# Giving two PSUM regions a bank each, by moving the gather weights from PSUM to SBUF, in a deformable-convolution kernel

## The chip, the cores and the metric

One Trainium2 chip, one core of it. The metric is the device time of one execution in microseconds (us); the time before is the median of three runs. All arithmetic is in float32.

## The reference

The input is `x` of shape (8, 32, 80, 80). Three deformable 3x3 convolutions follow each other, each with a group normalization of one channel per group (a mean and variance over each image's channel) where the code below says `_gn`. Each computes an offset map with an ordinary 3x3 convolution, samples its input at nine displaced points per pixel with bilinear weights, and multiplies the samples by a 3x3 kernel.

```python
def deform(x, offset, mask, weight):          # L0 without mask, C1 and C2 with sigmoid masks
    py, px = row + ky + off_y, col + kx + off_x        # nine taps per pixel
    for dy in (0, 1):
        for dx in (0, 1):                               # four corners
            iy, ix = floor(py) + dy, floor(px) + dx
            w = (1 - |py - iy|) * (1 - |px - ix|), 0 outside the image
            acc += w * x[iy, ix]                        # a gather
    return einsum('bckhw,ock->bohw', acc * mask, weight)

x = x + relu(batchnorm(deform(_gn(x), conv3x3(_gn(x)))))                     # L0
y = _gn(x)
h = gelu(batchnorm(deform(y, conv3x3(y))))                                   # C1
x = x + gelu(batchnorm(deform(h, conv3x3(h))) + y)                           # C2
```

## The kernel before

The eight images are worked as four pairs. There are three ways to get the samples of a group of pixels.

**Gathered tiles** (kind `g`, 16 x 16 pixels of both images of a pair, 4 units b = 0..3 of 128 pixels by 9 taps). GpSimd issues 36 indirect DMAs for a tile, 9 for each unit (`gather_tile`, L842): each reads 128 indices from `IDX` in SBUF and brings for each of 128 pixels a row of 4 corners x 32 channels from a table in HBM into `G`. There are 84 such tiles in C1 and 52 in C2, 136 in all, so 4896 indirect DMAs. VectorE then runs for each unit `scale` (L1927, `G` times the 144 corner weights of the tile, `WEIGHTS[q]`, broadcast over the channels), `halve` (L1934, adds two halves of `G`) and `sum_up` (L1941, `SUM` from `G`). `G` has room for one tile: GpSimd may gather unit b of the next tile when unit b of this one has been summed. The weights come from `weigh` (L1816 and L1826, the second multiplies by the mask); three buffers of them lie in one PSUM bank, `W4`.

**Dense windows** (kind `d`, L0): fixed windows of the image come in through the SP queue, VectorE multiplies them by nine weights (L2094, three operations for each PE group), TensorE sums them (L1060).

**Strips and half strips** (kinds `s` in C2 and `c` in C1): TensorE makes tap rows into PSUM (L1205, L1083), VectorE weights them from PSUM into SBUF (L1920, L2027), TensorE reduces them (L1214, L1093).

The order of the work is written out by hand, and every engine walks the same schedule. Up to 555 us there are dense windows only. Then `mix` takes gathered and dense steps by turns; a step `f` is a gathered tile with a half strip woven in (`consume_both`, 32 such steps). From about 4710 us on it is C2: for each pair 12 rounds (`round_`), each of which interleaves one strip with one gathered tile, and one lone gathered tile at the end. So 80 of the 136 gathered tiles are interleaved with strips and 56 are worked alone.

Each step also prepares a later tile: TensorE convolves for its offsets (L1012, 36 matmuls for a pair of halves; strips add L1016, half strips L1018) into `OFFC`, ScalarE copies them out (L1374), TensorE turns them (L970) into `OFFT`, and VectorE and ScalarE read `OFFT` for indices and masks. `OFFC` and `OFFT` are the two halves of one PSUM bank, `OFF`. So a convolution waits until the readers of the previous `OFFT` are done, `convolve_within` and `convolve_after_tile` have these waits.

```python
OFF = ps("OFF", [128, 512])
OFFC, OFFT = OFF[:, 0:256], OFF[:, 256:512]
W4 = ps("W4", [128, 512])
```

Of the kernel before, what the change touches and what calls it, by code (L numbers as in the profile page):

```python
# [19 lines left out]
CORNERS = 4  # L20
# [7 lines left out]
IDXS = UNITS * TAPS  # L28
# [7 lines left out]
GBUF = 3  # L36
TAPB = 3
PREP = 13
# [33 lines left out]
def build_program(nc, x, w_off, b_off, w_dcn, par, ident_d, base_y_d, base_x_d, bbase_d, out):  # L72
# [10 lines left out]
    with ctx:  # L83
# [13 lines left out]
        G = sb("G", [128, UNITS, TAPS, ROW])  # L97
        SUM = sb("SUM", [128, 2, TAPS, C])
        IDX = sb("IDX", [128, GBUF, IDXS], u32)
        FMAX = sb("FMAX", [128, IDXS * 2])  # L100
        FLAG = sb("FLAG", [1, 1], i32)
        CHK = sb("CHK", [128, 2])
# [6 lines left out]
        GT = SIDE3[:, 6 * IDXS:8 * IDXS].rearrange("p (n two) -> p n two", two=2)  # L109
        SIDES_C2 = SIDE3[:, 0:4 * IDXS].rearrange("p (n two s) -> p n two s", two=2, s=2)  # L110
        GT_C2 = SIDE3[:, 0:2 * IDXS].rearrange("p (n two) -> p n two", two=2)
        FLAT = sb("FLAT", [128, IDXS])
        OFFS = sb("OFFS", [128, 2, 128])
        SAMP = sb("SAMP", [TPG * C, 2, GROUPS, 128])
# [75 lines left out]
        GN2 = sb("GN2", [P, HALVES])  # L190

        BTP = [ps(f"BTP{i}", [128, 512]) for i in range(2)]
        OFF = ps("OFF", [128, 512])
        OFFC, OFFT = OFF[:, 0:256], OFF[:, 256:512]
        W4 = ps("W4", [128, 512])
        WEIGHTS = [W4[:, i * IDXS * CORNERS:(i + 1) * IDXS * CORNERS].rearrange("p (n s) -> p n s", s=CORNERS) for i in range(GBUF)]
        RED = [ps(f"RED{i}", [128, 512]) for i in range(2)]
        OUT = [ps(f"OUT{i}", [128, 512]) for i in range(2)]

# [78 lines left out]
        main = Pipe("")  # L278
# [600 lines left out]
        def _(pe):  # L879
            class on:  # L880
# [92 lines left out]
                        last = nc.tensor.transpose(OFFT[:, tt * m_out:(tt + 1) * m_out], OFFS[0:m_out, tt, :], IDENT[0:m_out, 0:m_out])  # L973
                    last.then_inc(seg.z.off_tr, 1)

                def convolve_within(seg, t, q, n, md, masks):
                    pe.wait_ge(seg.z.off_evac, n)
                    if seg.kind == "s":
                        pe.wait_ge(seg.z.mask_ready, masks)
                    else:  # L980
                        pe.wait_ge(seg.z.prep_v, PREP * (n - 1) + 1)
                    on.convolve_halves(seg, t, q, n, md)

                def convolve_after_tile(seg, t, q, n, md, tile_prep):
                    pe.wait_ge(seg.z.off_evac, n)
                    pe.wait_ge(main.prep_v, PREP * (n - 1) + 2)
                    pe.wait_ge(main.mask_ready, tile_prep[4] + 1)
                    on.convolve_halves(seg, t, q, n, md)

                def convolve_halves(seg, t, q, n, md):  # L990
                    z, s = seg.z, seg.s
                    if s == C2:
                        pe.wait_ge(c2_loaded, 16 * IMG)
                    if seg.kind == "c":
                        pe.wait_ge(const1_ready, 2)
                    m_out = 2 * NO[s]
                    cols = slice(seg.p % 2 * m_out, seg.p % 2 * m_out + m_out)
                    strip = seg.kind in "cs"
                    for k in range(TAPS):
                        for tt in range(2):  # L1000
                            out_ = OFFC[64 * tt:64 * tt + m_out, 0:128]
                            if strip:
                                at = (strip_row(seg, t) + 2 * tt + k // 3) * PW + k % 3
                                out_ = out_.rearrange("p (r c) -> p r c", c=SCOLS)
                                in_ = PAD[seg.src][:, at:at + 2 * PW].rearrange("p (r c) -> p r c", c=PW)[:, :, 0:SCOLS]
                            elif seg.kind == "d":
                                at = t * 256 + tt * 128 + (k // 3) * PW + k % 3
                                in_ = PAD[seg.src][:, at:at + 128]
                            else:
                                out_ = out_.rearrange("p (r c) -> p r c", c=TC)  # L1010
                                in_ = padded(seg.src, rect(tile(seg, t)) + (k // 3) * PW + k % 3)[:, :, tt * TC:(tt + 1) * TC]
                            last = nc.tensor.matmul(out_, WOFF[s][:, k, cols], in_, start=(k == 0), stop=(k == TAPS - 1 and not strip))  # L1012
                    for tt in range(2):
                        out_ = OFFC[64 * tt:64 * tt + m_out, 0:128]
                        if seg.kind == "s":
                            last = nc.tensor.matmul(out_, ROWS[0], PXP[0:1, 0:128], start=False, stop=True)  # L1016
                        if seg.kind == "c":
                            last = nc.tensor.matmul(out_, COLUMN1[:, 128:128 + m_out], COLUMN1[:, 0:128], start=False, stop=True)  # L1018
                    last.then_inc(z.off_conv, 1)

                def project_images(step, tt):
                    seg = step.seg
# [97 lines left out]
                def consume_both(step, half):  # L1120
                    for e in tb_evac:
                        pe.wait_ge(e, step.built)
                    for side, e in enumerate(xt1_evac):
                        pe.wait_ge(e, column_evacs(half.seg.p, side))
                    tiles = [(b, 0, step.po, b // 2) for b in range(UNITS)]
                    halves = [(im, 1, half.po, 0) for im in range(2)]
                    on.taps_half(half, 0, 0)
                    if step.prep:
                        on.convolve(*step.prep)
                    on.taps_half(half, 0, 1)  # L1130
                    on.reduce_half(half, 0, 0)
                    if step.prep:
                        on.turn_offsets(*step.prep)
                    on.taps_half(half, 0, 2)
                    on.turn_unit(step, 0)
                    on.reduce_half(half, 0, 1)
                    on.taps_half(half, 1, 0)
                    on.reduce_half(half, 0, 2)
                    on.project_units(step, tiles[0:1], 3)
                    on.turn_unit(step, 1)  # L1140
                    on.taps_half(half, 1, 1)
                    on.reduce_half(half, 1, 0)
                    on.project_units(step, [tiles[1], halves[0]], 5)
                    on.taps_half(half, 1, 2)
                    if half.prep:
                        on.convolve_after_tile(*half.prep, step.prep)
                    on.turn_unit(step, 2)
                    on.reduce_half(half, 1, 1)
                    on.project_units(step, tiles[2:3], 6)
                    on.turn_unit(step, 3)  # L1150
                    on.reduce_half(half, 1, 2)
                    if half.prep:
                        on.turn_offsets(*half.prep)
                    on.project_units(step, tiles[3:4], 7)
                    on.project_units(step, halves[1:2], 8)

# [84 lines left out]
                def round_(now, before, sprep, gprep, closes):  # L1241
                    masks = min(now.g.first + now.k + 2, GSEG[-1].first + len(REST))
                    for e in tb_evac:
                        pe.wait_ge(e, now.built)
                    for e in xt_evac:
                        pe.wait_ge(e, 5 * now.pairs)
                    with pe.Fori(0, 1):
                        for b in range(UNITS):
                            last, lb = (now, b - 1) if b else (before, UNITS - 1)
                            on.taps_of(now, b, 0)  # L1250
                            if last:
                                on.turn_sums(last, lb)
                                on.reduce(last, lb, 2)
                            if sprep and b == 1:
                                on.turn_offsets(*sprep)
                            if gprep and b == 3:
                                on.turn_offsets(*gprep)
                            on.taps_of(now, b, 1)
                            on.reduce(now, b, 0)
                            if sprep and b == 0:  # L1260
                                on.convolve_within(*sprep, masks)
                            if gprep and b == 2:
                                on.convolve_within(*gprep, masks)
                            on.taps_of(now, b, 2)
                            if last:
                                on.project_both(last, lb)
                            on.reduce(now, b, 1)
                        if closes:
                            on.turn_sums(now, UNITS - 1)
                            on.reduce(now, UNITS - 1, 2)  # L1270
                            on.project_both(now, UNITS - 1)
# [918 lines left out]
```

## Time and profile before

| | |
|---|---|
| median of three runs | 7131.98 us (7129.71 to 7132.74) |
| the profiled execution | 7121.95 us, its span 7120.1 us |
| TensorE busy (matmuls) | 82% of the span |
| GpSimd busy | 69%, none of it gathers before 555 us |
| VectorE busy | 67% |
| ScalarE busy | 30% |
| mean granted TensorE clock | 0.87 of full speed |

Busy shares are of the whole span. GpSimd's busy time counts the execution of an indirect DMA instruction only, not the 0.30 us between one and the next. The idle time that the profile puts down to "issue" is time in which the engine waited for nothing that the profile shows.

### The profile page before, as it was taken

The page shows a single profiled execution, that of the slowest core. Times are in us where ns is not written, and L with a number is a line of the kernel's source. Part 1 is how long each engine was busy: PE and PEld are TensorE (multiplying, and loading weights), DVE is VectorE, ACT ScalarE, POOL GpSimd, SP SyncE. Part 2 cuts the span into 40 slices and gives each one's busy share as a digit, 9 for nine tenths or more (in the row PEclk, how much of TensorE's full clock was granted, in tenths as well). Part 3 has the DMA queues.
Part 4 walks back from the last instruction along what each step waited for, and adds up shares of the span by engine and source line. Part 5 has one row for each costly group of instructions (what it writes and reads, how often), then busy time and mean ns, then how long its engine had stood idle before and what let it go on. Part 6 is the DMA issues. An engine that isn't in the chain of part 4 may idle for free. (4 is left out here: it accounts for less than half of the span.)

```text
span 7120.1 us, 123281 instructions
## 1 busy us (share of the span) xinstructions
PE 5822.1 (82%) x46325; PEld 4668.0 (66%) x46325; DVE 4798.3 (67%) x11223; ACT 2151.9 (30%) x3327; POOL 4936.6 (69%) x4909
## 2 busy tenths in 40 slices
PE   6985666664788887787887788879999998998996
PEld 6874555553566775566775565557777776776775
DVE  7885666665677775677875455546767776676665
ACT  1222222212222222222222222224444443443442
POOL 0006777776777776777776777767777777777776
PEclk9996777776888898888997788889999999998998
DMA  4322323232333332333332222223323333333332
GB/s 144 101 86 94 96 91 98 92 96 96 94 98 99 102 102 80 95 98 103 104 102 71 76 82 69 67 88 90 91 78 105 89 91 92 94 89 81 91 86 74
DMA packets 366225, 653.49 MB, mean 92 GB/s; under 512 B 113896, under 2 KB 272488, under 8 KB 357736
## 3 DMA queue, kind: packets, MB, share of 16 engines
q0 software_dynamic: 156672, 321.18, 16.1%
q1 hardware_dynamic: 209000, 324.67, 14.6%
q8 instruction: 380, 6.23, 0.4%
q14 instruction: 173, 1.42, 0.1%
HBM read 599.42 MB, written 46.07 MB: 91 GB/s over the span
## 5 line engine op out<-in xcount | busy, mean ns | idle before, releaser
L842 POOL DMA_INDIRECT G<-table,IDX x4896 | 4922.5, 1005 | 2137.5 <-issue 1989.0
L2094 DVE TENSOR_TENSOR ARENA<-ARENA 128x288 f32<-128x288 f32 x3744 | 1439.4, 449 | 240.1 <-PE RED L1060 216.0
L1060 PE MATMUL RED<-IDENT,ARENA 128*96 128x128 f32 x11232 | 1407.6, 287 | 213.1 <-DVE ARENA L2094 212.6
L1060 PEld LDWEIGHTS RED<-IDENT,ARENA 128*96 128x96 f32 x11232 | 1306.8, 133 | 297.7 <-issue 283.4
L1400 ACT ACTIVATE SAMP<-RED 96x384 f32<-96x384 f32 x1024 | 498.9, 487 | 3178.8 <-PE RED L1060 1314.6
L1927 DVE TENSOR_TENSOR G<-G,W 128x1152 f32<-128x1152 f32 x544 | 733.0, 1347 | 638.3 <-DMA G<-table,IDX 636.3
L1012 PE MATMUL OFF<-PAD,ARENA 128*54 128x128 f32 (+1 forms) x10944 | 793.9, 307 | 27.2 <-ACT PAD L1306 15.4
L1012 PEld LDWEIGHTS OFF<-PAD,ARENA 128*54 128x54 f32 (+1 forms) x10944 | 711.7, 141 | 129.7 <-issue 106.6
L1205 PE MATMUL BTP<-PAD,ARENA 80*128 x2304 | 748.1, 448 | 58.5 <-issue 26.8
L1045 PE MATMUL RED<-IDENT,SUM 128*96 128x128 f32 x672 | 159.4, 362 | 565.6 <-DVE SUM L1941 565.6
L1205 PEld LDWEIGHTS BTP<-PAD,ARENA 80*128 80x128 f32 x2304 | 398.7, 193 | 184.4 <-issue 94.0
L1214 PE MATMUL RED<-IDENT,ARENA 128*96 128x128 f32 x3840 | 499.3, 278 | 0.0
L1045 PEld LDWEIGHTS RED<-IDENT,SUM 128*96 128x96 f32 x672 | 81.4, 156 | 623.0 <-DVE SUM L1941 576.0
L1214 PEld LDWEIGHTS RED<-IDENT,ARENA 128*96 128x96 f32 x3840 | 425.1, 128 | 83.5 <-DVE PAD L1920 24.6
L1083 PE MATMUL BTP<-X 80*128 80x480 f32 x768 | 382.1, 623 | 86.8 <-ACT X L1344 43.5
L1205 PE MATMUL OUT<-PAD,ARENA 80*128 x1152 | 420.9, 448 | 0.0
L1934 DVE TENSOR_TENSOR G<-G 128x576 f32<-128x576 f32 x544 | 410.2, 754 | 7.7
L1030 PE MATMUL OUT<-SAMP,WDCN 96*32 96x128 f32 x3840 | 315.5, 307 | 92.1 <-ACT SAMP L1400 92.1
L1374 ACT ACTIVATE OFFS<-OFF,BOFF 54x128 f32<-54x128 f32 (+1 forms) x512 | 185.1, 362 | 503.3 <-PE OFF L1012 331.0
L2027 DVE TENSOR_TENSOR ARENA<-BTP,X 128x480 f32<-128x480 f32 x288 | 187.6, 651 | 220.1 <-PE BTP L1083 220.1
L1030 PEld LDWEIGHTS OUT<-SAMP,WDCN 96*32 96x32 f32 x3840 | 209.0, 121 | 180.5 <-ACT SAMP L1400 138.7
L1205 PEld LDWEIGHTS OUT<-PAD,ARENA 80*128 80x128 f32 x1152 | 225.1, 195 | 95.4 <-issue 6.8
(206 smaller groups left out, 6768.4 us busy)
## 6 DMA issues: line engine op xcount, KB each, us to landing
ARENA<-wtab SPq DMA_DIRECT2D x208, 800.0 KB
G<-table,IDX POOLq DMA_INDIRECT x4896
ARENA<-xo SPq DMA_DIRECT2D x96, 720.0 KB
table<-TB SPq DMA_DIRECT2D x64, 384.0 KB, 2.7
X<-xo SPq DMA_DIRECT2D x64, 360.0 KB
X<-x SPq DMA_DIRECT2D x2, 3200.0 KB, 22.5
out<-X SPq DMA_DIRECT2D x20, 320.0 KB
wtab<-TB SPq DMA_DIRECT2D x16, 384.0 KB, 2.8
```

The source lines that it names most:

```text
L842: pool.indirect_dma_start(G[:, b, k, :], None, tables[seg.table], bass.IndirectOffsetOnAxis(ap=IDX[:, q, b * TAPS + k:b * TAPS + k + 1], a ...
L1012: last = nc.tensor.matmul(out_, WOFF[s][:, k, cols], in_, start=(k == 0), stop=(k == TAPS - 1 and not strip))
L1030: last = nc.tensor.matmul(out_slot(seg, step.po)[at:at + C, tt * 128:(tt + 1) * 128], WDCN[:, seg.s, gr, :], SAMP[:, im, gr, :], start=(gr ...
L1045: last = nc.tensor.transpose(RED[b % 2][0:TPG * C, gr * 128:(gr + 1) * 128], SUM[:, b % 2, TPG * gr:TPG * (gr + 1), :].rearrange("p k c -> ...
L1060: last = nc.tensor.matmul(RED[b % 2][0:TPG * C, gr * 128:(gr + 1) * 128], PROD[gr][:, sft, :], IDENT[:, :], start=(sft == 0), stop=(sft == ...
L1083: nc.tensor.matmul(TAP[c % TAPB][:, 0:TAPW1], TX1[p][im][:, k, :], XT1[p][:, im, row:row + WY1, :].rearrange("p w c -> p (w c)"), start=Tr ...
L1205: nc.tensor.matmul(TAP[c % TAPB][:, 0:TAPW], TXB[tt][:, im, k, :], XT[:, bass.ds(bases[k] + (im * H + row) * C, TAPW)], start=True, stop=T ...
L1214: last = nc.tensor.matmul(RED[1][0:TPG * C, gr * 128:(gr + 1) * 128], PRODS[gr][:, w, :], IDENT[:, :], start=(w == 0), stop=(w == WY - 1), ...
L1400: nc.scalar.activation(SAMP[:, x], RED[x][0:TPG * C, 0:GROUPS * 128].rearrange("p (g n) -> p g n", g=GROUPS), ACT.Copy).then_inc(z.samp_re ...
L1927: nc.vector.tensor_tensor(out=slots, in0=slots, in1=WEIGHTS[q][:, b * TAPS:(b + 1) * TAPS, :].rearrange("p k s -> p (k s)").unsqueeze(2).t ...
L1934: nc.vector.tensor_tensor(out=g[:, :, 0:2 * C], in0=g[:, :, 0:2 * C], in1=g[:, :, 2 * C:], op=ALU.add).then_inc(z.halved, 1)
L2094: last = nc.vector.tensor_tensor(out=PROD[gr][:, :, j * C:(j + 1) * C].rearrange("p (dy dx) c -> p dy dx c", dy=3), in0=win[:, gr:gr + 3, ...
```

## The change

`OFFC` and `OFFT` become PSUM tensors of a bank each. To make room, the gather weights leave PSUM: buffers 0 and 1 are a new SBUF tensor, and buffer 2, which only C2 uses, lies in the upper half of the scratch tensor `SIDES`. With a bank each, a convolution no longer waits for the readers of `OFFT`; these waits move to the turning, which is what overwrites `OFFT`. In `consume_both` the convolution for the next half strip also moves ahead of the third group of taps of the second image. The same number of instructions of every kind remains.

```diff
@@ buffers
+        W4 = sb("W4", [128, 2, IDXS, CORNERS])
+        WEIGHTS = [W4[:, 0], W4[:, 1], SIDE3[:, 4 * IDXS:8 * IDXS].rearrange("p (n s) -> p n s", s=CORNERS)]
-        OFF = ps("OFF", [128, 512])
-        OFFC, OFFT = OFF[:, 0:256], OFF[:, 256:512]
-        W4 = ps("W4", [128, 512])
-        WEIGHTS = [W4[:, i * IDXS * CORNERS:(i + 1) * IDXS * CORNERS].rearrange("p (n s) -> p n s", s=CORNERS) for i in range(GBUF)]
+        OFFC = ps("OFFC", [128, 512])
+        OFFT = ps("OFFT", [128, 512])
@@ TensorE
-                def convolve_within(seg, t, q, n, md, masks):
+                def convolve_within(seg, t, q, n, md):
                     pe.wait_ge(seg.z.off_evac, n)
-                    if seg.kind == "s":
-                        pe.wait_ge(seg.z.mask_ready, masks)
-                    else:
-                        pe.wait_ge(seg.z.prep_v, PREP * (n - 1) + 1)
-                    on.convolve_halves(seg, t, q, n, md)
-
-                def convolve_after_tile(seg, t, q, n, md, tile_prep):
-                    pe.wait_ge(seg.z.off_evac, n)
-                    pe.wait_ge(main.prep_v, PREP * (n - 1) + 2)
-                    pe.wait_ge(main.mask_ready, tile_prep[4] + 1)
                     on.convolve_halves(seg, t, q, n, md)
+                def turn_within(seg, t, q, n, md, masks):
+                    if masks is None:
+                        pe.wait_ge(seg.z.prep_v, PREP * n)
+                    elif seg.kind == "s":
+                        pe.wait_ge(seg.z.mask_ready, masks)
+                    else:
+                        pe.wait_ge(seg.z.prep_v, PREP * (n - 1) + 1)
+                    on.turn_offsets(seg, t, q, n, md)
+
+                def turn_after_tile(seg, t, q, n, md, tile_prep):
+                    pe.wait_ge(main.prep_v, PREP * (n - 1) + 2)
+                    pe.wait_ge(main.mask_ready, tile_prep[4] + 1)
+                    on.turn_offsets(seg, t, q, n, md)
@@ TensorE, consume_both
                     on.project_units(step, [tiles[1], halves[0]], 5)
+                    if half.prep:
+                        on.convolve_within(*half.prep)
                     on.taps_half(half, 1, 2)
-                    if half.prep:
-                        on.convolve_after_tile(*half.prep, step.prep)
...
                     if half.prep:
-                        on.turn_offsets(*half.prep)
+                        on.turn_after_tile(*half.prep, step.prep)
@@ TensorE, round_
-                                on.turn_offsets(*sprep)
+                                on.turn_within(*sprep, masks)
...
-                                on.turn_offsets(*gprep)
+                                on.turn_within(*gprep, masks)
...
-                                on.convolve_within(*sprep, masks)
+                                on.convolve_within(*sprep)
...
-                                on.convolve_within(*gprep, masks)
+                                on.convolve_within(*gprep)
```

## Rows read from the trace of the kernel before

**Rows 1.** Groups by line and form: busy us, mean ns of one, idle before and releaser

```profile
L842 POOL DMA_INDIRECT G<-table,IDX x4896 | 4922.5, 1005 | 2137.5 <-issue 1989.0 <-DVE SUM L1941 148.5
L1927 DVE TENSOR_TENSOR G<-G,W 128x1152 f32<-128x1152 f32 x544 | 733.0, 1347 | 638.3 <-DMA G<-table,IDX 636.3
...
L1934 DVE TENSOR_TENSOR G<-G 128x576 f32<-128x576 f32 x544 | 410.2, 754 | 7.7
...
L1941 DVE TENSOR_TENSOR SUM<-G 128x288 f32<-128x288 f32 x544 | 246.8, 454 | 7.8
...
L1920 DVE TENSOR_TENSOR ARENA<-BTP,PAD 128x320 f32<-128x320 f32 x384 | 181.1, 490 | 130.1 <-PE BTP L1205 119.0 <-PE RED L1214 9.7
...
L1826 DVE TENSOR_TENSOR W<-W,MASK 128x144 f32<-128x144 f32 x136 | 43.0, 316 | 116.4 <-ACT MASK L1387 113.5
```

**Rows 2.** Instructions on tile G: gathers' ns min/median/max, first and last start

```profile
L842 POOL DMA_INDIRECT G<-table,IDX x4896: 938/945/4458, 555.7 to 7102.1; - x196
```

**Rows 3.** Waits of GpSimd, whole span: us in total, times, longest us

```profile
POOL G L842 <- issue: 1989.0, 4846, 512.6
POOL G L842 <- DVE SUM L1941: 148.5, 50, 29.3
```

**Rows 4.** Waits of GpSimd, from 5210 us to the end

```profile
POOL G L842 <- DVE SUM L1941: 4.3, 14, 0.3
```

**Rows 5.** Chain that ended last, longest pieces: start us, us, what

```profile
5862.77 2.19 PE OFF L1012 x36
5933.66 1.37 POOL G L842
```

**Rows 6.** Timeline of GpSimd from 5240 us: start us, us

```profile
5241.60 0.94 POOL L842 DMA_INDIRECT G<-table,IDX  x1 [0.30 <-issue]
5242.85 0.94 POOL L842 DMA_INDIRECT G<-table,IDX  x1 [0.30 <-issue]
5244.09 1.44 POOL L842 DMA_INDIRECT G<-table,IDX  x1 [0.30 <-issue]
```

**Rows 7.** Timeline of VectorE from 5240 us, an interleaved tile

```profile
5240.81 1.34 DVE L1927 TENSOR_TENSOR G<-G,W 128x1152 f32<-128x1152 f32 x1
5242.55 0.96 DVE L1920 TENSOR_TENSOR ARENA<-BTP,ARENA 128x320 f32<-128x320 f32 x2 [0.39 <-PE BTP L1205]
...
5243.96 0.75 DVE L1934 TENSOR_TENSOR G<-G 128x576 f32<-128x576 f32 x1
```

**Rows 8.** Timelines of GpSimd and VectorE from 611 us: a broadcast operand

```profile
611.99 1.15 POOL L842 DMA_INDIRECT G<-table,IDX  x1 [0.30 <-issue]
...
611.50 0.83 DVE L2094 TENSOR_TENSOR ARENA<-ARENA 128x288 f32<-128x288 f32 x2
```

**Rows 9.** Windows by stretch, tile G alone: length, DVE and POOL busy (x), clock, DMA

```profile
4700.00:7110.00 2410.00, 529.23 (x624) 1803.75 (x1852) 0.94 0.33 88
```

**Rows 10.** Timeline of VectorE from 603 us, a lone tile

```profile
603.23 1.35 DVE L1927 TENSOR_TENSOR G<-G,W 128x1152 f32<-128x1152 f32 x1 [8.59 <-DMA G<-table,IDX]
604.62 0.76 DVE L1934 TENSOR_TENSOR G<-G 128x576 f32<-128x576 f32 x1
605.41 0.46 DVE L1941 TENSOR_TENSOR SUM<-G 128x288 f32<-128x288 f32 x1
```

**Rows 11.** Groups by line and form: the convolution of a pair of halves

```profile
L1012 PE MATMUL OFF<-PAD,ARENA 128*54 128x128 f32 x7200 | 567.1, 324 | 25.2 <-ACT PAD L1306 15.4 <-issue 6.5 <-DVE W L1826 3.3
```

**Rows 12.** Timeline of TensorE from 4040 us, half strip's convolution in an f step

```profile
4040.73 2.19 PE L1012 MATMUL OFF<-PAD,ARENA 128*54 128x128 f32 x36
4042.85 0.43 PE L1018 MATMUL OFF<-X 2*54 2x128 f32 x4
```

**Rows 13.** Timelines of GpSimd and VectorE from 2953 us: the long case

```profile
2955.97 4.01 POOL L842 DMA_INDIRECT G<-table,IDX  x1 [0.30 <-issue]
...
2955.35 1.18 DVE L2094 TENSOR_TENSOR ARENA<-ARENA 128x288 f32<-128x288 f32 x3
```

## The prediction, written before the changed kernel was run

> **What bounds the kernel now.** I read the groups by line first. GpSimd is busy 4922.5 us with 4896 gathers [rows 1], 69% of the span, which looks like room. The view of the tile `G` and the waits of GpSimd correct this. The first gather starts at 555.7 us, the last at 7102.1 [rows 2], 6546.4 us. The idle time "issue" is 1989.0 us in 4846 gaps, one of them 512.6 us (before the first gathers) [rows 3]; the rest is 1476.4 / 4845 = 0.305 us each. Every gather therefore costs a usual 0.945 us [rows 2] and a gap of 0.30, a period of 1.245 us. Busy time and gaps, 4922.5 + 4895 x 0.305 = 6415.5 us, leave only 131 us of 6546.4 in which GpSimd stood still; its waits for `SUM` say the same, 148.5 us in 50 waits [rows 3] less 0.3 each. From 5210 us to the end it never waits longer than the ordinary gap [rows 4]. The chain that ended last confirms it for the tail: TensorE up to about 5862 us, then GpSimd's gathers [rows 5]. So what counts is what the change does to a gather. Time on TensorE counts only where GpSimd gets ahead.
>
> **What stretches a gather.** A gather usually takes 0.945 us, the mean is 1.005 [rows 1, 2]. In the timelines, the gather that starts at 5244.09 takes 1.44 us [rows 6]: it started while L1934, which reads `G` twice and hence has two inputs in SBUF, was running from 5243.96 to 5244.71 [rows 7]. The gather ends at 5245.53, 0.82 us after L1934. A gather that starts at 5241.60 beside L1927 (5240.81 to 5242.15, weights in PSUM) takes 0.94, as does one at 5242.85 beside L1920, whose first input is in PSUM [rows 6, 7]. L2094 has two inputs in SBUF, one of them a broadcast of weights: the pair from 611.50 ends at 612.33, and the gather of 611.99 ends at 613.14, 0.81 us later [rows 8]. So I read: if a VectorE instruction with two SBUF inputs is running when a gather starts, the gather waits for its end and then takes 0.82 us. The unhindered gather has 0.945 - 0.82 = 0.13 us before that point, so the price is the remaining time of the instruction less 0.13.
>
> The Trainium skill, "SBUF — State Buffer", section "Who interferes with whom", reports a probe in which a `tensor_tensor` did not stall a DMA issued from GpSimd. By that the move of the weights would cost nothing; the two stretched gathers above speak against it, and it is a rival below.
>
> **The change part by part.**
>
> *L1927 gets its second input from SBUF.* 544 instructions of 1.347 us [rows 1] join the kind that stretches. With starts of gathers every 1.245 us, each one is met at a random phase: mean price (1.347 - 0.13)^2 / (2 x 1.245) = 0.595 us, times 544 = +324 us. Bounds: 0 if nothing is held, 1.22 x 544 = +664 if every L1927 starts just before a gather. To test the formula on before: it gives L1934 0.156 and L1941 0.042 us each, 0.79 us for the four of a tile. From 4700 to 7110 us 1852 gathers took 1803.75 us [rows 9], 53.6 more than 1852 x 0.945, or 1.04 us a tile of 36. This fits, since small strip operations with two SBUF inputs share it.
>
> *Relief.* A gather held by L1927 ends 0.82 us after it, the next starts 0.82 + 0.30 = 1.12 after it. In a lone tile L1934 runs from 0.04 to 0.80 and L1941 to 1.29 after L1927's end [rows 10], so the next start falls into L1941 alone, and pays 0.04 in place of 0.198. The 56 lone tiles have 4 each: 224 x 0.158 = -35 us. In an interleaved tile L1934 runs from 1.81 to 2.56 after the end [rows 7], the second start falls at 2.37 and pays 0.06 in place of 0.156: up to 320 (80 tiles) x 0.10 = -32, but its place varies, so I take half. Together -50 (0 to -108, the whole of 544 x 0.198).
>
> *L1826* gets two SBUF inputs as well: 0.316 us [rows 1], by the same formula 0.014 x 136 = +2 us.
>
> *Duration of the VectorE instructions.* L1934 and L1941 (SBUF) give (754 - 454) / 288 = 1.04 ns per element and 154 ns fixed; L1920 and L1927 (PSUM) have 157 and 147 ns fixed [rows 1]. I expect L1927 within 10 ns of now, 5 us in all on an engine that waits 636 us for gathers: 0. The Trainium skill, "VectorE: DVE Perf Modes", section on the TRN2 errata, has the fixed part of VectorE 62 cycles lower from SBUF than from PSUM. That would be an estimated 65 ns x 544 = 35 us less VectorE time, and a sum 35 us lower at most; the rows here show no such difference.
>
> *The waits that leave the convolutions.* TensorE's idle time before L1012 is 25.2 us, of which 15.4 is the normalization's output and 3.3 weights; with "issue" at most 9.8 us could belong to these waits [rows 11]. In rounds the position of the convolution is as before. Hidden behind GpSimd's continuous gathers; 0, bounds -10 and 0. The moved waits fall on turnings, which come a quarter of a round later, when the mask and the strip's rows are done; 0. If they weren't done, `turn_within` would hold the tap rows queued behind it on TensorE, and VectorE's weighting of those.
>
> *The convolution moved in `f` steps.* It is 36 + 4 matmuls, 2.19 + 0.43 = 2.6 us [rows 12], now ahead of three tap groups that VectorE waits for. 16 half-strip convolutions less the 3 first ones make 13 moved, 13 x 2.6 = 34 us if VectorE were the bound there. GpSimd's gathers hide it: 0, bounds 0 and +34.
>
> *What GpSimd's idle time absorbs.* Of the 131 us, four waits are about 28 us or 17 us (the longest 29.3 [rows 3]), at the starts of segments, where the other engines normalize or build tables; these move along. The remaining 31 us can be used up, and some gathers of the run-up before each long wait aren't awaited by VectorE: -45 (0 to -131).
>
> **Sum:** 324 - 50 + 2 - 45 = +231 us. Made against the profiled execution, 7121.95 + 231 = 7353 us; the median of the runs shown is 10 us above that execution, so 7363, I say 7362 us. Low, with all idle time and most relief used: 7132 + 326 - 131 - 90 = 7237. High, with no relief and nothing absorbed: 7132 + 326 + 34 = 7492.
>
> **Rivals.**
> 1. *Nothing is held.* Reading the same tensor twice (`G<-G`) might be what holds a gather, and L1927 with `G` and the weights might not. The Trainium skill's probe, named above, would have it so too. Against it: L2094 with its broadcast [rows 8]. Time 7132; with the moved convolution felt in the `f` steps 7166. Chance of "no change" 0.05.
> 2. *Faster.* The ports don't matter, and a convolution that no longer waits saves its waits, 10 us: 7122. It decides only if rival 1's condition holds too and TensorE is the bound; it is so only in part of C2 [rows 5]. 0.03.
> 3. *A held gather stays held* through the whole chain L1927, L1934, L1941. For it: one gather of 4.01 us during back-to-back L2094 [rows 13], where each instruction starts before the previous one has ended (three of 449 ns in 1.18 us). Against it: between L1927 and L1934 there is a gap of 40 ns [rows 10]. In the 224 lone cases it would add 1.2 us each, 269 us: 7630. 0.08.
>
> **How the numbers follow.** My forecast has 0.84. The range is 7237 to 7492, the bounds of its unknown terms; rivals 1 to 3 lie outside with 0.16. About 0.2% (14 us) is what a measurement here can tell from no change. Slower: 0.84 + 0.08 = 0.92; same 0.05; faster 0.03.
>
> **What would show it.** Mean of a gather from 1.005 to about 1.06 us or more (+276 us of busy time, 324 - 50 + 2, over 4896). A gather that starts inside L1927 takes up to 2.16 us and ends 0.82 us after it. L1927 still takes 1.34 to 1.36 us. The waits of GpSimd for `SUM` shrink from 148.5 to about 100 us. VectorE's wait for gathers before L1927 grows from 636 us. In pair 0 of C2 the chain passes from TensorE to GpSimd. Wrong if gathers beside L1927 stay at 0.945 us, if the gathers find a phase that misses L1927 (its start is triggered by a landing, so the phase isn't free), or if held gathers outlast L1927.

## The result, and the profile after

| | before, measured beside it | after |
|---|---|---|
| median (8 runs each) | 7133.4 us (7127.7 to 7145.2) | 7322.4 us (7311.5 to 7343.6) |
| ratio | 1 | 1.0269 [1.0255, 1.0284] |
| span of the profiled execution | 7120.1 us | 7310.9 us |
| mean granted TensorE clock | 0.87 | 0.86 |

The changed kernel is slower by 2.7%. The forecast was +231 us, measured was +189.0; the profiled spans differ by 190.8. From the PE section on, its lines are numbered 4 higher: L1927 is now L1931, L1934 is L1938, L1941 is L1945, L1205 is L1209, L2094 is L2098; the convolution L1012 is L1002.

First the page: the busy time of each engine.

```profile
PE 5865.3 (80%) x46325; PEld 4691.6 (64%) x46325; DVE 4796.7 (66%) x11223; ACT 2152.1 (29%) x3327; POOL 5156.9 (71%) x4909
```

VectorE, whose operand was moved, is as busy as before (4798.3 us then). GpSimd, of which the change touches no instruction, is busy 220.3 us longer (4936.6 then). The groups by line and form say which instructions grew (busy us, mean ns | idle before):

```profile
L842 POOL DMA_INDIRECT G<-table,IDX x4896 | 5142.8, 1050 | 2108.9 <-issue 1987.8 <-DVE SUM L1945 120.8 <-DMA table<-TB 0.3
L1931 DVE TENSOR_TENSOR G<-G,W 128x1152 f32<-128x1152 f32 x476 | 648.1, 1361 | 841.1 <-DMA G<-table,IDX 838.7
L1931 DVE TENSOR_TENSOR G<-G,SIDES 128x1152 f32<-128x1152 f32 x68 | 92.4, 1359 | 98.5 <-DMA G<-table,IDX 98.5
L1938 DVE TENSOR_TENSOR G<-G 128x576 f32<-128x576 f32 x544 | 411.0, 756 | 7.7
L1002 PE MATMUL OFFC<-PAD,ARENA 128*54 128x128 f32 x7200 | 564.2, 323 | 25.2 <-ACT PAD L1310 15.4 <-issue 6.5 <-DVE W L1830 3.3
```

The same 4896 gathers take 5142.8 us instead of 4922.5 [rows 1]. The gaps called "issue" are unchanged (1987.8 against 1989.0), and GpSimd's waits for `SUM` are shorter by 27.7 us (120.8 against 148.5). 220.3 us more of gathers, less 27.7 of waits and 1.2 of "issue", are 191.4 us, within a microsecond the span's +190.8. The scaling itself takes 14 ns more than before. The convolution's idle time, 25.2 us with the same three releasers as in [rows 11], has not changed by a tenth of a microsecond: the waits that the second bank freed it from had cost nothing.

The instructions on tile `G` (ns min/median/max, first to last start) show that the usual gather is still the old one:

```profile
L842 POOL DMA_INDIRECT G<-table,IDX x4896: 940/945/4737, 553.7 to 7293.8; - x196
```

So more gathers are stretched, or by more. The window that answers to [rows 9], with nearly the same number of gathers, lets that be read in the interleaved part (length, DVE and POOL busy (x), clock, DMA share, GB/s):

```profile
4820.00:7300.00 2480.00, 533.50 (x624) 1880.57 (x1855) 0.93 0.32 86
```

1880.57 - 1855 x 0.945 = 127.6 us of stretching, against 53.6 before.

Now two places in the timelines, VectorE and GpSimd around 629 and around 603 us.

```profile
629.54 1.36 DVE L1931 TENSOR_TENSOR G<-G,W 128x1152 f32<-128x1152 f32 x1
...
603.12 1.43 DVE L1931 TENSOR_TENSOR G<-G,W 128x1152 f32<-128x1152 f32 x1 [8.57 <-DMA G<-table,IDX]
```

```profile
630.00 1.71 POOL L842 DMA_INDIRECT G<-table,IDX  x1 [0.30 <-issue]
...
603.16 0.94 POOL L842 DMA_INDIRECT G<-table,IDX  x1 [0.30 <-issue]
```

At 630.00 the gather starts inside the scaling, which ends at 630.90; the gather ends at 631.71, 0.81 us later. That is the hold that the prediction read from L1934 and L2094 [rows 6 to 8]. It is the rule over the whole trace: of the gathers that start at least 50 ns into a scaling and at least 150 ns before its end, all 361 are held and end 0.81 to 0.83 us after it. In the kernel before there are 430 such gathers beside the scaling, and 527 beside L1920 and L2027, whose first input is in PSUM; none of them is longer by even 15 ns. At 603.16 the gather starts only 40 ns after the scaling, takes the usual 0.94, and it is the scaling that takes longer, 1.43 in place of 1.36. Over all scalings of this trace, sorted by how much later than the scaling the gather started (a negative number: ahead of it), the edge lies between 40 and 50 ns:

```
gather starts after the scaling by   gathers   stretched, mean   scaling takes, mean
   -90 to -70 ns                       66        0.03 us            1.351 us
   -70 to   0 ns                       55        0.02               1.367
     0 to  40 ns                       64        0.05               1.405
    40 to  50 ns                       18        0.59 (9 of 18)     1.395
    50 to  90 ns                       44        1.17 (all)         1.357
```

The waits of VectorE and of GpSimd (us in total, times, longest):

```profile
DVE G L1931 <- DMA G<-table,IDX: 937.2, 220, 10.3
```

```profile
POOL G L842 <- DVE SUM L1945: 120.8, 46, 29.6
```

VectorE waits 937 us for gathers where it waited 636 before. In the chain that ended last, the share of GpSimd went from 13% to 19% and that of TensorE from 15% to 7%. Its order of time, from 5350 us:

```profile
5357.39 2.20 PE OFFC L1002 x36
5359.59 1.27 PE BTP L1209 x4
5362.41 1.03 POOL G L842
```

TensorE gives way to GpSimd at 5362 us, where before its convolutions are in the chain up to 5862.77 us [rows 5]. Pair 0 of C2 (until about 5430 us) stays on TensorE for all but its last part.

I then counted over all gathers of both traces what each holding instruction costs (time over 0.945 us, put down to the VectorE instruction under which the gather began):

```
us of stretching by holder      before    after
scaling (L1927/L1931)              0      240.6   (341 gathers by over 0.1 us)
halve (L1934/L1938)               74.9     18.5
sum_up (L1941/L1945)              13.2     20.0
dense multiplication (L2094)     167.6    180.2
```

The changes are 240.6 - 56.4 + 6.8 + 12.6 = 203.6, and the rest of the 220.3 is spread over small operations.

### The profile page after: what moved, and what is told of

The parts are those of the page before. It is cut to its first block and busy times, and to the rows that moved or that the text cites. A ratio compares the mean times of both kernels' runs of the same rounds, so it can differ in the third digit from the quotient of the medians.

```text
span 7310.9 us, 123281 instructions
## 1 busy us (share of the span) xinstructions
PE 5865.3 (80%) x46325; PEld 4691.6 (64%) x46325; DVE 4796.7 (66%) x11223; ACT 2152.1 (29%) x3327; POOL 5156.9 (71%) x4909
## 5 line engine op out<-in xcount | busy, mean ns | idle before, releaser
L842 POOL DMA_INDIRECT G<-table,IDX x4896 | 5142.8, 1050 | 2108.9 <-issue 1987.8
L2098 DVE TENSOR_TENSOR ARENA<-ARENA 128x288 f32<-128x288 f32 x3744 | 1439.8, 449 | 242.6 <-PE RED L1064 218.4
L1404 ACT ACTIVATE SAMP<-RED 96x384 f32<-96x384 f32 x1024 | 498.7, 487 | 3316.7 <-PE RED L1064 1317.0
L1931 DVE TENSOR_TENSOR G<-G,W 128x1152 f32<-128x1152 f32 x476 | 648.1, 1361 | 841.1 <-DMA G<-table,IDX 838.7
L1209 PE MATMUL BTP<-PAD,ARENA 80*128 x2304 | 757.5, 452 | 75.3 <-DVE ARENA L1924 39.4
L1002 PE MATMUL OFFC<-PAD,ARENA 128*54 128x128 f32 (+1 forms) x10944 | 789.4, 306 | 27.2 <-ACT PAD L1310 15.4
L1002 PEld LDWEIGHTS OFFC<-PAD,ARENA 128*54 128x54 f32 (+1 forms) x10944 | 707.5, 141 | 121.0 <-issue 98.2
L1209 PEld LDWEIGHTS BTP<-PAD,ARENA 80*128 80x128 f32 x2304 | 403.2, 195 | 208.2 <-issue 118.8
L1209 PE MATMUL OUT<-PAD,ARENA 80*128 x1152 | 419.6, 447 | 0.0
L1938 DVE TENSOR_TENSOR G<-G 128x576 f32<-128x576 f32 x544 | 411.0, 756 | 7.7
L1378 ACT ACTIVATE OFFS<-OFFC,BOFF 54x128 f32<-54x128 f32 (+1 forms) x512 | 185.3, 362 | 442.3 <-PE OFFC L1002 321.9
L1399 ACT ACTIVATE SAMP<-RED 96x384 f32<-96x384 f32 x192 | 93.5, 487 | 742.1 <-PE RED L1106 573.0
```

Of the source, the lines that this page charges most:

```text
L842: pool.indirect_dma_start(G[:, b, k, :], None, tables[seg.table], bass.IndirectOffsetOnAxis(ap=IDX[:, q, b * TAPS + k:b * TAPS + k + 1], a ...
L1209: nc.tensor.matmul(TAP[c % TAPB][:, 0:TAPW], TXB[tt][:, im, k, :], XT[:, bass.ds(bases[k] + (im * H + row) * C, TAPW)], start=True, stop=T ...
L1404: nc.scalar.activation(SAMP[:, x], RED[x][0:TPG * C, 0:GROUPS * 128].rearrange("p (g n) -> p g n", g=GROUPS), ACT.Copy).then_inc(z.samp_re ...
L1931: nc.vector.tensor_tensor(out=slots, in0=slots, in1=WEIGHTS[q][:, b * TAPS:(b + 1) * TAPS, :].rearrange("p k s -> p (k s)").unsqueeze(2).t ...
L1938: nc.vector.tensor_tensor(out=g[:, :, 0:2 * C], in0=g[:, :, 0:2 * C], in1=g[:, :, 2 * C:], op=ALU.add).then_inc(z.halved, 1)
L2098: last = nc.vector.tensor_tensor(out=PROD[gr][:, :, j * C:(j + 1) * C].rearrange("p (dy dx) c -> p dy dx c", dy=3), in0=win[:, gr:gr + 3, ...
```

## The experiments

Ratios are to the kernel before on the same chip, since its median differs from chip to chip (7133 to 7171 us). "Hold" is the counted stretching.

**1. The weights' place alone** (`weights_only`, once more as `weights_again`). One bank for `OFF` as before, the order and waits of before.

```diff
+        W4 = sb("W4", [128, 2, IDXS, CORNERS])
+        WEIGHTS = [W4[:, 0], W4[:, 1], SIDE3[:, 4 * IDXS:8 * IDXS]...]
...
-        W4 = ps("W4", [128, 512])
-        WEIGHTS = [W4[:, i * IDXS * CORNERS:(i + 1) * IDXS * CORNERS]... for i in range(GBUF)]
```

> The kernel before with one part of the change: the gather weights lie in SBUF (buffer 2 in SIDES), while OFFC and OFFT stay halves of one bank and all waits and the order of the convolutions stay as before. Theory (the weights' place stretches the gathers, all else is hidden): as the changed kernel, 1.025 to 1.029 of before, about +190 us, mean of a gather 1.05 us. Rival (the banks, the moved waits or the moved convolution cost something): clearly under 1.02, and the missing part is theirs. Rival (they save something that the weights' price covers): over 1.03.

Measured: 7340.23 against 7170.61, ratio 1.0234 [1.0220, 1.0248], a little below the 1.025 that was expected at least. The group of the gathers:

```profile
L842 POOL DMA_INDIRECT G<-table,IDX x4896 | 5160.8, 1054 | 2105.1 <-issue 1988.3 <-DVE SUM L1941 116.4 <-DMA table<-TB 0.3
```

On this chip the kernel before was 0.5% slower than on the first, so I ran this kernel and the whole change once more side by side:

> The weights in SBUF and nothing else, again. Theory (all of the loss is theirs): the same as the changed kernel on this chip within 0.2%. Rival (the banks, the waits and the moved convolution add the 0.35% by which the two ratios so far differ): 0.2 to 0.5% under the changed kernel.

> The changed kernel itself, beside the two parts below on the same chip, since the ratios so far come from different chips. 1.023 to 1.028.

Measured: `weights_again` 7326.92, 1.0263 [1.0245, 1.0281]; `after_again` 7335.92, 1.0275 [1.0259, 1.0292], before 7143.89. The weights' place alone gives 1.0263 of the 1.0275. The intervals overlap, so what the rest of the change brings or costs can't be told from nothing.

**2. The moved convolution alone** (`moved_only`), with `OFF` in one bank and all old waits.

```diff
-                    on.taps_half(half, 1, 2)
                     if half.prep:
                         on.convolve_after_tile(*half.prep, step.prep)
+                    on.taps_half(half, 1, 2)
```

> The kernel before with the other thing that can be done alone: in the f steps the half strip's convolution, with its old waits, stands ahead of the third tap group of the second image. Theory: hidden behind the gathers, 0.999 to 1.001. Rival: VectorE gets three tap groups 2.6 us later in 13 steps, up to +34 us, 1.003 to 1.005.

Measured: 7142.44 against 7143.89, ratio 0.9998 [0.9987, 1.0009]. Of the 34 us that it might have cost nothing is seen, as forecast.

**3. The scaling in two halves** (`after_split`). Each half is one instruction over 18 of the 36 slots, the same work in all.

```diff
+                    half = TAPS * CORNERS // 2
...
+                    for i in range(2):
+                        part = slice(i * half, (i + 1) * half)
+                        nc.vector.tensor_tensor(out=slots[:, part], in0=slots[:, part],
+                                                in1=weights[:, part]...
```

> The changed kernel with the scaling of a unit (1152 elements, 1.36 us, two SBUF inputs) cut into two instructions of 576 elements (about 0.75 us each). Theory (a gather that starts inside such an instruction waits for the end of that one instruction): the price at random phase falls from 0.595 to 2 x 0.154 = 0.31 us a unit; from the 0.44 that the changed kernel's trace shows, I expect 0.25 to 0.35, so 50 to 100 us less than the changed kernel: ratio to before 1.013 to 1.020, though VectorE works 0.15 us more on each unit. Rival (a held gather stays held through a chain of such instructions): as the changed kernel or slower, 1.027 to 1.04, with gathers of up to 2.3 us beside the scaling.

Measured: 7303.08 against 7170.61, 1.0182 [1.0166, 1.0197]. `weights_only` took 7340.23 us on the same chip, so the halving gave back about 37 us. VectorE and GpSimd at 603 us:

```profile
603.21 1.43 DVE L1935 TENSOR_TENSOR G<-G,W 128x576 f32<-128x576 f32 x2 [8.56 <-DMA G<-table,IDX]
```

```profile
603.26 1.52 POOL L842 DMA_INDIRECT G<-table,IDX  x1 [0.30 <-issue]
```

The two instructions follow one another without a gap (2 x 0.756 in 1.43 us), the first ends at about 603.97, and the gather ends at 604.78, 0.81 us after the *first*. The same holds for 179 of the 180 gathers that start at least 50 ns into a first half and 150 ns before its end; one was held through the second half too. So a hold ends with the instruction that caused it, a chain does not carry it on here, and rival 3 falls for the scaling. The scaling's holds are 142.8 us, against 240.6 in after and 220 in `weights_only`. The gathers together are only 40.6 us shorter than in `weights_only` (5120.2 against 5160.8): `halve` holds more (40 us against 22), and very long holds (over 2.2 us each), the subject of experiment 5, came to 179 us here and 156 in `weights_only` (111 in after, on another chip).

**4. Two attempts that say little.** `after_pause` put two one-column memsets ahead of the scaling (in all tiles but the last), to shift its start against the gathers.

```diff
                     dve.wait_ge(z.gathered[b], ...)
+                    for col in range(0 if isinstance(m, int) and m + 1 == len(GATHERED_ALL) else 2):
+                        nc.vector.memset(CHK[:, col:col + 1], 0.0)
```

> The changed kernel with two memsets of one column (together 0.2 to 0.3 us) after the wait for a unit's gathers and before its scaling. Theory that the start of the scaling is tied to the gathers' own rhythm: in the changed kernel the 222 scalings that wait for a landing start around the start of a gather, 100 ns before to 30 ns after; a pause moves them behind it, so that the gather has gone through and the next one starts 1.0 us later, near the scaling's end: 30 to 90 us less than the changed kernel, ratio 1.014 to 1.023. Rival (the phase is as good as random): no change, or up to 20 us more, ratio 1.027 to 1.030.

Measured: 7347.41, 1.0246 [1.0231, 1.0262], no gain where 1.014 to 1.023 was expected. Inconclusive, since the shift of 0.2 to 0.3 us was not made:

```profile
L1932 DVE MEMSET CHK<- 128x1 f32 x1080 | 36.4, 59 | 97.4 <-DMA G<-table,IDX 96.6
```

A memset takes 59 ns and overlaps what follows. The start moved by some tens of ns at most: 7 gathers start 50 to 90 ns after the scaling, where `weights_only` on the same chip has 23 and after has 44, and the scaling's holds are 204 us, against 220 and 241. The long holds (170 us, against 156 and 111) cover this in the total.

`before_reduce` starts from the kernel before and replaces `halve` and `sum_up` by one instruction with a single input:

```diff
-                    nc.vector.tensor_tensor(out=g[:, :, 0:2 * C], in0=g[:, :, 0:2 * C], in1=g[:, :, 2 * C:], ...
...
-                    nc.vector.tensor_tensor(out=SUM[:, b % 2], in0=g[:, :, 0:C], in1=g[:, :, C:2 * C], ...
+                    nc.vector.reduce_sum(SUM[:, b % 2], G[:, b].rearrange("p k (s c) -> p k c s", s=CORNERS), ...
```

> The kernel before (weights in PSUM) with halve and sum_up, which have two SBUF inputs (0.75 + 0.45 us a unit), replaced by one reduce_sum over the four corners, 1152 elements with one SBUF input, about 1.35 us. Theory: a VectorE instruction with one SBUF input holds no gather, so the 88 us that gathers lose beside L1934 and L1941 in the kernel before come back: 60 to 95 us faster, ratio 0.987 to 0.992. Rival (any VectorE instruction that reads SBUF for long holds gathers, whatever its count of inputs): 1.35 us in place of 1.2 costs more, ratio 1.01 to 1.03. A third possibility is that the read over a stride of 32 elements makes the reduction much longer than 1.35 us, and VectorE becomes the bound.

Measured: 7179.77, 1.0008 [0.9998, 1.0018], where 0.987 to 0.992 was expected.

```profile
L1937 DVE TENSOR_REDUCE SUM<-G 128x288 f32<-128x1152 f32 x544 | 1167.6, 2146 | 7.7
```

```profile
L842 POOL DMA_INDIRECT G<-table,IDX x4896 | 4936.3, 1008 | 2192.2 <-issue 1974.2 <-DVE SUM L1937 217.7 <-DMA table<-TB 0.3
```

No gather was held beside the reduction, so the 88 us of L1934 and L1941 did come back. But with its strided input it takes 2.146 us, 0.94 more than the two it replaces. GpSimd's waits for `SUM` rose by 69 us, and the holds under L2094 by about 100. What this instruction with one input does is shown; that it would pay is not.

**5. The long holds.** Counted over the traces, gathers of more than 2.2 us were 41 in before (94 us) and 48 in after (111 us), the worst of them under back-to-back L2094 and small operations that overlap one another by some tens of ns, as in [rows 13]. Their sum differs between traces for a reason that isn't known: 111 us in after and 112 in `after_again`, 138 in `weights_again`, 156 in `weights_only`; 125 in `moved_only`, which has its weights in PSUM as before. `before_gap` is the kernel before, with a wait of VectorE on its own previous results between groups of three L2094 where gathers run (steps 26 and later), so that the overlap is broken at each group.

```diff
                             dve.wait_ge(prod_used, ...)
+                            if d >= DENSE:
+                                dve.wait_ge(prod, 12 * d + 3 * b + gr)
```

> The kernel before (weights in PSUM); in the dense steps that alternate with gathered tiles, each group of three L2094 waits for the end of the group ahead of it, which opens a gap where now each starts about 80 ns before the last one ends. In the trace of before, about 40 gathers that start in such a run are held through several instructions, up to 4.4 us, about 95 us in all. Theory (the port goes to the gather once VectorE's instructions don't overlap): gathers of over 1.6 us nearly vanish, 30 to 90 us faster, ratio 0.987 to 0.996. Rival (a held gather waits however the instructions are spaced, or VectorE's 0.1 us for each of 936 groups costs as much): 0.998 to 1.006.

Measured: 7092.55 against 7143.89, ratio 0.9933 [0.9918, 0.9947], faster than either kernel. The group of the gathers and their line on tile `G`:

```profile
L842 POOL DMA_INDIRECT G<-table,IDX x4896 | 4813.0, 983 | 2219.9 <-issue 1982.4 <-DVE SUM L1941 237.5
```

```profile
L842 POOL DMA_INDIRECT G<-table,IDX x4896: 938/944/2160, 555.6 to 7075.3; - x196
```

The longest gather is 2.16 us instead of 4.46; none is above 2.2. `moved_only` is the nearest to before that was taken on the same chip; its gathers:

```profile
L842 POOL DMA_INDIRECT G<-table,IDX x4896 | 4945.2, 1010 | 2136.8 <-issue 1986.6 <-DVE SUM L1941 149.6 <-DMA table<-TB 0.6
```

Against it 132.2 us of gathers are saved (4945.2 - 4813.0), and 87.9 of them become waits for `SUM` (237.5 - 149.6), because GpSimd now gets ahead of VectorE and TensorE in places. With 4.2 us less of "issue" the net is 48.5 us, and the spans differ by 49.2 (7142.2 against 7093.0): the 0.7%.

The same wait in the changed kernel, with the scaling whole and in halves, and a sparser form of it in the kernel before (ahead of three of a step's twelve groups, `3 * b + gr in (3, 4, 8)`):

> The changed kernel with the gaps between the groups of L2094. It takes the long holds out of the comparison, which vary by chance between otherwise like kernels: gathers over 2.2 us lost 94 us in before, 111 to 156 us in the changed kernel and its like. Theory: 1.010 to 1.018 of before, so 120 to 170 us over the kernel before with gaps (0.9933), and the difference in gathers' busy time between these two kernels is what the weights in SBUF cost by themselves, 200 to 240 us by 544 scalings of 0.38 to 0.44 us. Rival (the loss came through the long holds): within 0.5% of the kernel before with gaps.

> The changed kernel with the gaps and with the scaling cut in two instructions of 576 elements. Theory (price by the square of an instruction's length): scalings and their gathers lose about 140 to 160 us in place of about 230; ratio 0.4 to 0.9% under the changed kernel with gaps. Rival (a chain holds as one instruction): the same as that kernel.

> The kernel before with only three of the twelve gaps a dense step (ahead of groups 3, 4 and 8). With all gaps the long holds vanished, but GpSimd's waits for SUM grew from 148 to 237 us, since VectorE lost about 0.1 us in each group. Theory: fewer gaps keep most of the holds away and give back part of these waits: 0.988 to 0.993. Rival: the long holds return with the runs of instructions between the gaps, 0.994 to 1.000.

Measured against 7122.71: `after_gap` 7237.71, 1.0154 [1.0138, 1.0169]; `split_gap` 7198.37, 1.0104 [1.0089, 1.0120]; `before_gap3` 7122.84, 0.9998 [0.9989, 1.0007]. Their gathers, in this order:

```profile
L842 POOL DMA_INDIRECT G<-table,IDX x4896 | 5006.8, 1023 | 2172.2 <-issue 1983.8 <-DVE SUM L1945 188.1 <-DMA table<-TB 0.3
```

```profile
L842 POOL DMA_INDIRECT G<-table,IDX x4896 | 4943.0, 1010 | 2201.6 <-issue 1988.2 <-DVE SUM L1949 213.5
```

```profile
L842 POOL DMA_INDIRECT G<-table,IDX x4896: 939/944/4384, 555.5 to 7109.9; - x196
```

With the long holds away (4 are left in `after_gap`, the longest 2.40 us), the moved weights still cost 5006.8 - 4813.0 = 193.8 us of gathers (the scaling's holds 228.7 us, 0.42 each), and the ratios 1.0154 and 0.9933 are 2.2% apart. So the bulk of the loss doesn't come from long holds. Halving the scaling takes 228.7 to 155.8 us of holds and 7237.71 to 7198.37 us, a cleaner comparison than experiment 3. And the break is needed at every group: with three only, the 4.38 us gather is back (89 us of long holds), and so is the time.

**6. The best version** (`gap_halves`): `before_gap`, and `halve` cut into two instructions of 288 elements.

```diff
+                    for i in range(2):
+                        nc.vector.tensor_tensor(out=g[:, :, i * C:(i + 1) * C], in0=g[:, :, i * C:(i + 1) * C],
+                                                in1=g[:, :, (2 + i) * C:(3 + i) * C], op=ALU.add)
```

> The kernel before with all gaps (0.9933 of before, on another chip) and, in addition, halve cut in two instructions of 288 elements (about 0.45 us each in place of 0.75). Theory (price by the square of the length): the 75 us that gathers lose beside L1934 fall to about 40, VectorE works 0.15 us more on each of 544 units, mostly in time in which it waits: 0.986 to 0.993, 20 us or so under the kernel with gaps alone. Rival (VectorE is by now the bound where GpSimd waits for SUM): 0.993 to 0.999.

Measured: 7076.62 against 7127.54, 0.9927 [0.9911, 0.9942].

```profile
L842 POOL DMA_INDIRECT G<-table,IDX x4896 | 4777.5, 976 | 2235.0 <-issue 1971.9 <-DVE SUM L1942 263.1
```

The holds of `halve` went from 74.9 to 30.3 us and the gathers are 35.5 us shorter than in `before_gap`, but 25.6 us of it went into waits for `SUM`. Both ratios are below before's; whether the cut adds anything to `before_gap` can't be told.

## Why the prediction was right, and where its size was off

**What bounds the kernel: right.** 69% busy GpSimd was the engine whose own duration counted. +220.3 us on it, less 27.7 us of absorbed waits, is the change of the span.

**The mechanism: right.** The weights' place alone gives 1.0263 of 1.0275. All 361 gathers in reach of the scaling are held and end 0.81 to 0.83 us after it; of 430 before none was. The Trainium skill, "SBUF — State Buffer", section "Who interferes with whom", reports from a probe that a `tensor_tensor` did not stall a DMA that GpSimd issued; by that, rival 1 would have come out at 7132. The gather at 630.00 us and the +2.6% of `weights_again` contradict it for indirect DMAs and two SBUF inputs. The prediction took only this from the section. The same section of the Trainium skill also states that a VectorE instruction with two SBUF inputs contends with a GpSimd instruction that reads SBUF. A gather reads its indices from `IDX` in SBUF, and the 361 and the 430 gathers agree with that rule.

**The size of the scaling's holds: the term that missed.** The prediction put 324 us; measured are 240.6 us, 0.44 each (0.42 in `after_gap`) in place of 0.595. The error was the assumption that a gather's start meets the scaling at a random phase. The prediction named this as a way to be wrong. At random, the 130 ns from 90 ns ahead of the scaling's start to 40 ns behind it would hold 544 x 130 / 1245 = 57 gathers' starts; the table above has 185 there, all but a few of them free of a hold. The costly place, 50 to 90 ns, has 44 in place of 17, at 1.17 us each. From 90 to 400 ns, where a hold costs about 1 us, only 57 start in place of 135. The starts bunch around the scaling's start, and more of them on the free side. The 222 scalings with VectorE idle ahead of them cost 0.41 us on average, the other 322 cost 0.47. Why the starts bunch is argued only: a landing, which releases the scaling, follows a gather at a set distance, and a hold ends at a set distance behind VectorE's instruction. The experiment that should have shifted the starts, with the memsets, moved them too little to tell.

**Relief: right.** Forecast -50, counted -56.4 for `halve` and +6.8 for `sum_up`, -49.6 together.

**Absorbed by GpSimd's waits: -28, not -45.** Forecast was 324 - 50 + 2 - 45 = 231. Measured is 241 - 50 - 28 = 163, and 28 us of smaller items that the sum did not have (L2094's 12.6 among them) give 191. That the miss came out at 40 us and not at 83 is owed to those and to the 17 us that the waits absorbed less, and this is luck. L2094's 12.6 us are within what like kernels differ by (167 us of holds in before, 195 in `moved_only`). The range is no merit of this term either: the same 326 us stand in its low and in its high end, though the prediction itself bounded the 324 by 0 and 664 and named the phase as a way to be wrong. The measured time lies inside by the room that was left for relief and absorption.

**No duration change of VectorE, no gain from the freed waits, no cost of the moved convolution: right.** The scaling takes 1.361 us, 14 ns more where 10 were allowed, a small miss; a part of it is what it pays when a gather starts beside it (1.405 in 64 cases). The Trainium skill, "VectorE: DVE Perf Modes", section on the TRN2 errata, would by its cycle table have it an estimated 65 ns shorter from SBUF; 1.347 from PSUM and 1.361 from SBUF don't agree with that. `moved_only` is 0.9998.

**Three of the signs missed.** The mean of a gather became 1.050, below the "about 1.06 or more", which is the mis-sized term again. GpSimd's waits for `SUM` fell to 120.8 us and not to about 100. And pair 0 of C2 passed to GpSimd only near its end: the last TensorE convolution of the chain is at 5357 us.

**Rivals.** 1 and 2 fall with `weights_again`. Rival 3 is refuted for the scaling by `after_split`, but what it was built on is real: overlapping dense multiplications do keep a gather waiting for up to 4.7 us, in both kernels alike. The prediction used it as an argument for a rival only, and did not see that it was 94 us of the kernel before.

The second bank was not tried with the weights still in PSUM: with them nine banks would be needed, and the eight that the kernel has are all in use. By `weights_again` beside `after_again` nothing can be told of a gain from it here.

## What to carry to other kernels

Where GpSimd issues indirect DMAs one after another, an operand's place is a cost of GpSimd's: a `tensor_tensor` with both inputs in SBUF holds the gather that starts under it; one with an input in PSUM doesn't, and neither does a `tensor_reduce`. A single input is no safeguard by itself, as the `tensor_scalar` below shows. Before such a move, count the instructions that would join the kind, price each by its remaining time at a gather's start, and give the random-phase figure a margin, since the phase isn't free (here the holds came to three quarters of it). Freeing a wait is worth nothing until a row shows idle time behind it, and an engine whose busy share is 69% can still be the one that sets the end.

## What the runs showed of the hardware

- The order of the two starts decides within some 10 ns. A gather that starts 50 ns or more after the VectorE instruction is held and ends 0.81 to 0.83 us after it; one that starts up to 40 ns after it passes (61 of 64 cases), and the VectorE instruction takes some 50 ns more (1.405 against 1.357 in the table, 1.43 at 603.12 us).
- A gather that waits behind VectorE instructions that overlap one another can miss several of them (4.46 us in before, 4.74 in after). A wait of VectorE on its own last result between groups of three ends that: the longest gather is then 2.16 us. L2094's instructions overlap less by it, and their busy time grows from 1439.4 to 1476.9 us.
- A `tensor_scalar` with one input tensor in SBUF holds a gather too: in the kernel before, both gathers that started inside L1617 and all three inside L1852. The gather below starts at 563.30 us and ends 0.81 us after L1617.

```profile
562.71 1.95 DVE L1617 TENSOR_SCALAR PAD<-X,GNS,GNB 128x3200 f32<-128x3200 f32 x1
```

```profile
563.30 2.16 POOL L842 DMA_INDIRECT G<-table,IDX  x1 [0.30 <-issue]
```

- A `tensor_reduce` over 1152 elements with the innermost input stride of 32 elements takes 2.146 us; the two additions over 576 and 288 elements that give the same sums take 1.208 together.
